# Final stage of a fused attention and expert kernel: six of its norms computed on ScalarE and VectorE instead of GpSimd, with two small moves on TensorE

## The chip, the cores and the metric

The program runs on one core of one Trainium2 chip. The metric is the device time of one execution in microseconds. Engines go by the profile's names: PE (TensorE), DVE (VectorE), ACT (ScalarE), POOL (GpSimd), SP (SyncE, which issues DMAs).

## What is computed

Tokens x of shape (32, 64, 128), a context of the same shape and a mask pass through four residual blocks, all in float32:

```
x = x + autocorrelation_attention(norm(x), ctx)     # rfft, top 4 delays of 64
x = x + experts(norm(x))                            # 8 experts, top 2, capacity 512
x = x + norm_g0_beta0(attention(norm(x), ctx, mask) @ Wo + bo)
x = x + norm(x) @ sum_k(weights[k] * W[ids[k]]).T + bias
norm(v) = (v - mean) / sqrt(var + 1e-5)
```

An expert is gelu(rows @ w1 + b1) @ w2 + b2 on the rows sent to it, and each token adds its two experts' rows, times its two gates.

## The kernel before, in words

The 2048 tokens are 16 tiles of 128, worked in 8 groups of 2 tiles (PER = 2, LAST = 7). Each engine has its own list of instructions, written out by hand; engines wait for each other by semaphores, and a queue does nothing out of its order. DVE's `drain()` makes an instruction wait until those before it have finished.

*First stage* (`sweep`): the first attention, group by group, with later steps lagging behind. Step k of PE's loop also turns x1 of group k - 4 into `bank[7]` (L968) and multiplies it with the gate's weights (L920), the logits lying in the same bank behind the turned tile; ACT copies both out (L692, L665). PE turns a group only once the logits of the group before are copied out. DVE ranks the logits and builds, with PE, POOL and ACT, a table `row_of` that says which token's row is in which slot of which expert.

*Experts*: POOL gathers each expert's 512 rows from DRAM with four indirect DMAs (L555) into one of two buffers. PE turns them (`turn_rows`, L1050; expert 0's in two halves, L1056), runs the first layer (L1073; expert 0's L1062), and the second (L1083) in 4 chunks c of the hidden columns behind ACT's gelu (L749). `expert(e)` turns the rows of expert e + 1 between its own first and second layer. DVE copies the next w1 (L1437), does `side_work(e)`, long instructions over all tiles among them (L1465 to L1485), and adds the bias (L1507); SP writes the result rows to DRAM.

*Final stage*: POOL gathers each tile's result rows (`gather(t)`, two indirect DMAs, L576), 5 tiles ahead (AHEAD), and between the gathers, once per group, raises variances to the power -0.5 (`deviations`, L583). One such call takes up to three rows of two columns: the norm of x2 of group k (row 0), of the attention's result of group k - 2 (row 1), of x3 of group k - 3 (row 2). DVE's loop over k = 0..6 does, in order: `gated_rows(k)` (the two gated sums of a tile, L1523, a drain between first and second experts), then with those norms `scaled_scores(k-1)` (L1535) and `attended(k-3)` (L1546), `peak` (L1541), sums (L1554, L1558), `scaled_eps(k-2)` (L1566), moments (L1562), `finished(k-4)` (L1585, which makes the output), and the variances (L1574, L1570, L1577), the last of which lets POOL start. PE turns and multiplies in `scores`, `turn_x3`, `turn_p`, `adapter`, `weighted`; ACT's loop is `squared(k-2)`, `turned_x2(k)`, `turned_x3(k-3)`, `exponentials(k-1)`, `offset_x3(k-3)`, `turned_p(k-1)`. Group 7 and the steps that lag are written out behind the loops; their norms come from POOL too.

## Time and profile before

| | us |
|---|---|
| median of 3 runs | 227.31 |
| lowest, highest | 225.22, 227.93 |
| the profiled execution | 225.59 |
| its span, first to last instruction | 223.5 |
| busy: PE, DVE, POOL, ACT | 180.5, 140.6, 127.0, 112.6 |

The profile is one execution; its times count from the span's start. The first gather of the final stage is issued at 154.77 us, so a third of the span is that stage.

### The profile page before, as it was taken

To read this page: it belongs to the slowest core of one execution; us is meant where nothing else is said; L and a number is where in the kernel's file an instruction comes from. 1 tells how busy PE (TensorE), PEld (TensorE's weight loads), DVE (VectorE), ACT (ScalarE), POOL (GpSimd) and SP (SyncE) were. 2 spreads that over 40 slices of the span, in tenths; PEclk is the share of its full clock that TensorE was granted. 3 is DMA by queue.
4 is the path that set the end of the run, shared out by engine and by line. 5 is a ranking of instruction groups with operands and counts; after the bars stand their busy time and mean duration, and the time that the engine had idled before them with its cause. 6 is when DMAs were issued, how large, how long until landed. Compare 5 with 4: busy or idle time off the path is not lost.

```text
span 223.5 us, 4106 instructions
## 1 busy us (share of the span) xinstructions
PE 180.5 (81%) x1133; PEld 141.3 (63%) x1133; DVE 140.6 (63%) x604; ACT 112.6 (50%) x313; POOL 127.0 (57%) x140
## 2 busy tenths in 40 slices
PE   7888899998898878599999999990058876777970
PEld 2577799997886766387668766870045554455750
DVE  4776788999877895276465443251245577778771
ACT  2478889876434696515533553333013455444730
POOL 5223015455567367778787778502777787884330
PEclk9999999999999999999999999996555699999998
DMA  6958994000000001113222233111211111221011
GB/s 213 278 115 299 322 266 186 26 23 26 25 23 28 26 0 47 50 36 94 82 54 78 82 94 94 47 48 48 58 47 47 47 50 35 64 68 35 26 47 47
DMA packets 19768, 18.35 MB, mean 82 GB/s; under 512 B 2544, under 2 KB 16166, under 8 KB 19622
## 3 DMA queue, kind: packets, MB, share of 16 engines
q1 hardware_dynamic: 17370, 13.40, 19.7%
q0 software_dynamic: 2368, 4.73, 8.1%
q8 instruction: 8, 0.13, 0.3%
q14 instruction: 10, 0.08, 0.1%
q10 hardware_dynamic: 12, 0.00, 0.0%
HBM read 13.93 MB, written 4.19 MB: 81 GB/s over the span
## 4 chain that ended last, share of the span: by engine, by line
PE 44%; POOL 21%; issue 11%; DVE 10%; ACT 5%; DMA 3%; DVEq 2%; SPq 0%; POOLq 0%; ACTq 0%
POOL y_all L576 13%; PE bank L1083 13%; PE bank L1073 11%; POOL rstd L583 3%; PE bank L849 3%; POOL h_g L545 2%; PE bank L949 2%; PE bank L1062 2%; PE bank L897 2%; POOL xh_g L537 1%; PE bank L1050 1%; DMA xr_g<-expert_rows_in,row_of 1%; DMA expert_rows_out<-y_g 1%; PE bank L898 1%; PE bank L909 1%
## 5 line engine op out<-in xcount | busy, mean ns | idle before, releaser
L555 POOL DMA_INDIRECT xr_g<-expert_rows_in,row_of x32 | 37.6, 1174 | 12.3 <-issue 9.1
L576 POOL DMA_INDIRECT y_all<-expert_rows_out,from_slot x32 | 30.7, 960 | 19.9 <-DMA expert_rows_out<-y_g 11.2
L749 ACT ACTIVATE h_g<-bank,cols 128x512 f32<-128x512 f32 x32 | 21.7, 687 | 30.4 <-PE bank L1073 29.6
L1083 PE MATMUL bank<-w_all,h_g 128*128 (+1 forms) x256 | 29.9, 275 | 0.0
L1083 PEld LDWEIGHTS bank<-w_all,h_g 128*128 128x128 f32 x256 | 29.3, 192 | 0.5 <-issue 0.5
L1073 PE MATMUL bank<-xrT_g,w_g 128*128 128x512 f32 x56 | 25.2, 592 | 0.0
L531 POOL TENSOR_TENSOR rstd<-ve,cst 128x2 f32<-128x2 f32 x8 | 5.7, 714 | 27.3 <-DVE ve L1357 27.3
L1523 DVE SCALAR_TENSOR_TENSOR x_all<-y_all,gate,x_all 128x128 f32<-128x128 f32 x32 | 10.3, 349 | 16.0 <-DMA y_all<-expert_rows_out,from_slot 15.4
L583 POOL TENSOR_TENSOR rstd<-ve,cst 128x2 f32<-128x2 f32 (+2 forms) x13 | 12.9, 993 | 9.9 <-DVE ve L1577 7.0
L1437 DVE COPY w_g<-w_all 128x512 f32<-128x512 f32 x8 | 3.4, 426 | 21.0 <-PE bank L1073 15.3
L1073 PEld LDWEIGHTS bank<-xrT_g,w_g 128*128 128x128 f32 x56 | 10.1, 190 | 10.0 <-issue 9.8
L1118 PE MATMUL bank<-cst,x_all 128*128 128x128 f32 x16 | 4.2, 351 | 14.5 <-DVE x_all L1523 14.3
L537 POOL TENSOR_SCALAR xh_g<-x_all,mv,rstd 128x128 f32<-128x128 f32 x16 | 13.0, 822 | 1.4 <-DMA expert_rows_in<-xh_g 0.6
L1118 PEld LDWEIGHTS bank<-cst,x_all 128*128 128x128 f32 x16 | 2.0, 165 | 17.3 <-issue 11.5
L1507 DVE TENSOR_TENSOR y_g<-bank,b_b 128x512 f32<-128x512 f32 x8 | 5.5, 692 | 9.4 <-PE bank L1083 9.4
L1173 PE MATMUL bank<-vw_all,pT_g 128*128 128x256 f32 x32 | 9.7, 428 | 1.4 <-ACT pT_g L810 1.4
L567 POOL DMA_INDIRECT a_rows<-in_L_ffn_W,a_idx x8 | 9.0, 1126 | 2.4 <-issue 2.4
L1131 PE MATMUL bank<-kT_all,x2T_g 128*128 128x128 f32 x32 | 6.6, 341 | 4.3 <-DVE q_g L1535 4.3
L781 ACT ACTIVATE x2T_g<-bank 128x256 f32<-128x256 f32 x8 | 3.1, 383 | 13.9 <-PE bank L1118 13.7
L1131 PEld LDWEIGHTS bank<-kT_all,x2T_g 128*128 128x128 f32 x32 | 5.5, 244 | 6.9 <-ACT x2T_g L781 4.3
L512 POOL TENSOR_TENSOR rstd<-ve,power 128x2 f32<-128x2 f32 (+2 forms) x4 | 4.1, 1018 | 10.3 <-DVE ve L1231 10.3
L773 ACT ACTIVATE qk_g<-bank 128x128 f32<-128x128 f32 x16 | 4.3, 273 | 9.2 <-PE bank L1173 9.2
(256 smaller groups left out, 506.0 us busy)
## 6 DMA issues: line engine op xcount, KB each, us to landing
w_all<-in_L_ffn_w SPq DMA_DIRECT2D x1, 2048.0 KB, 10.4
expert_rows_out<-y_g SPq DMA_DIRECT2D x8, 256.0 KB, 2.3
mask_i<-in_mask_Bx1xS_ik SPq DMA_DIRECT2D x1, 1024.0 KB, 7.1
expert_rows_in<-xh_g SPq DMA_DIRECT2D x8, 128.0 KB, 1.8
out<-fin_g SPq DMA_DIRECT2D x8, 128.0 KB, 1.8
ctx_all<-in_ctx SPq DMA_DIRECT2D x1, 768.0 KB, 7.6
cst<-in_constants SPq DMA_DIRECT2D x1, 640.0 KB, 4.4
x_all<-in_x SPq DMA_DIRECT2D x2, 256.0 KB, 3.5
```

Of the source, the lines that this page charges most:

```text
L537: last = pool.tensor_scalar(xh2_g[:, t, :], x1_all[:, i, :], mv2[:, i, 0:1], rstd2[:, i:i + 1], ALU.subtract, ALU.mult)
L555: pool.indirect_dma_start(out=xr_g[:, e % 2, c, :], out_offset=None, in_=xbuf, in_offset=bass.IndirectOffsetOnAxis(ap=row_of[:, e * SC + c ...
L567: pool.indirect_dma_start(out=a_rows[:, i, :], out_offset=None, in_=WA.rearrange("a o d -> (a o) d"), in_offset=bass.IndirectOffsetOnAxis( ...
L576: pool.indirect_dma_start(out=y_all[:, t, k, :], out_offset=None, in_=ybuf, in_offset=bass.IndirectOffsetOnAxis(ap=from_slot[:, k, t:t + 1 ...
L583: pool.tensor_tensor(rstd3[:, slot, rows, :], ve3[:, slot, rows, :], neghalf[:, 0:3 * PER].rearrange("p (n t) -> p n t", n=3)[:, rows, :], ...
L749: act.activation(h_g[:, c, :], bank[1 + c][:, :], ACT.Gelu, bias=cols36[:, bass.ds(HC * e + c, 1)]).then_inc(s_gelu, 1)
L849: pe.matmul(bank[7][:, :].rearrange("p (a b) -> p a b", b=P), ones16[:], ones16[:].unsqueeze(1).to_broadcast([P, 4, P]), start=True, stop= ...
L1073: pe.matmul(bank[1 + c][:, :], w1_g[:, c * P:(c + 1) * P], xrT_g[:], start=True, stop=True).then_inc(s_f1, 1)
L1083: last = pe.matmul(bank[6][:, s * D:(s + 1) * D], h_g[:, c, s * P:(s + 1) * P], w2_all[:, bass.ds(e, 1), c, :].rearrange("p a d -> p (a d) ...
L1131: last = pe.matmul(bank[7][:, t * P:(t + 1) * P], x2T_g[:, t * P:(t + 1) * P], kT_all[:, PER * g + t, :], start=True, stop=True)
L1173: last = pe.matmul(bank[4 + 2 * (g % 2)][:, 2 * t * D:2 * (t + 1) * D], pT_g[:, t * P:(t + 1) * P], vw_all[:, PER * g + t, :, :].rearrange ...
L1523: last = v.scalar_tensor_tensor(out=x1_all[:, i, :], in0=y_all[:, i, k, :], scalar=gate[:, k, i:i + 1], in1=x1_all[:, i, :], op0=ALU.mult, ...
```

## The change

1. The norms of slots 0 to 5 (SEEDED = 6) leave POOL. ACT's `seeds(k)`, at the end of its loop's step k, makes a first guess of var^-0.5: Exp with a scale and a bias on the variance's bits read as an integer, which is a rough logarithm; then Square of that guess, times a half. DVE refines it in two Newton steps, five instructions: `lack` between the two halves of `gated_rows`, then `nearer`, `square_nearer`, `last_lack` and `deviation` with a drain behind each, ahead of `scaled_scores`. `scaled_eps` moves up among them, and the x2 variance becomes the last of a step.
2. POOL issues all 32 gathers in one go; each tile has its own semaphore. Only the seven norms from slot 6 on stay on POOL.
3. In the first stage the logits of groups 4 to 7 go to `bank[3]` instead of `bank[7]`, so PE turns the next group without waiting for their copy-out. Instead the logits wait for the copy-out of what lay in `bank[3]`, and the keys and values behind the stage wait for the last logits.
4. In expert 0 the turning of expert 1's rows moves from ahead of the second layer to its middle, behind chunk 1.

```diff
@@ gpsimd
-            for t in range(AHEAD):
+            for t in range(TILES):
                 gather(t)
 
-            for k in range(LAST):
-                deviations(k + 1, k, slice(0, 3 if k > 2 else 2 if k == 2 else 1))
-                for t in range(PER * k + AHEAD, min(PER * k + AHEAD + PER, TILES)):
-                    gather(t)
-
+            for k in range(SEEDED, LAST):
+                deviations(k + 1, k, live_rows(k))
             deviations(LAST + 1, LAST, slice(0, 2))
@@ scalar
+            def seeds(k):
+                rows = live_rows(k)
+                act.wait_ge(s_var3, k + 1)
+                act.activation(near3[:, k, rows, :], ve3[:, k, rows, :].bitcast(I32), ACT.Exp,
+                               bias=seed_bias, scale=SEED_SCALE).then_inc(s_near3, 1)
+                act.wait_ge(s_near3, k + 1)
+                act.activation(half3[:, k, rows, :], near3[:, k, rows, :], ACT.Square, scale=0.5 ** 0.5
+                               ).then_inc(s_half3, 1)
...
                 if k > 0:
                     turned_p(k - 1)
+                if k < SEEDED:
+                    seeds(k)
@@ tensor
                 if on(k, 5):
                     pe.wait_ge(s_xT2_ev, j - 4)
+                    if k == GROUPS + 1:
+                        pe.wait_ge(s_w2_ev, 1)
+                    elif k > GROUPS + 1:
+                        pe.wait_ge(s_logit_ev, j - 5)
                     for t in range(PER):
-                        last = pe.matmul(bank[7][:, GC + t * EXPERTS:GC + (t + 1) * EXPERTS],
+                        last = pe.matmul(logit_bank(k)[:, GC + t * EXPERTS:GC + (t + 1) * EXPERTS],
                                          xT2_g[:, t * P:(t + 1) * P], wgc[:], start=True, stop=True)
...
-                        pe.wait_ge(s_logit_ev, j - 4)
+                        pe.wait_ge(s_logit_ev, min(j, GROUPS) - 4)
...
             pe.wait_ge(s_w3_ev, 1)
+            pe.wait_ge(s_logit_ev, GROUPS)
...
-                if nth is not None:
+                if nth is not None and not first:
                     turn_rows(e + 1, next_half, nth)
                 if not first:
                     pe.wait_ge(s_y, e)
                 for c in range(HC):
+                    if first and c == HC // 2:
+                        turn_rows(e + 1, next_half, nth)
                     pe.wait_ge(s_gelu, HC * e + c + 1)
@@ vector
+            def lack(k):
+                rows = live_rows(k)
+                v.wait_ge(s_half3, k + 1)
+                v.scalar_tensor_tensor(out=lack3[:, rows, :], in0=half3[:, k, rows, :], scalar=-NEAR,
+                                       in1=ve3[:, k, rows, :], op0=ALU.mult, op1=ALU.mult)
...
             for k in range(LAST):
-                gated_rows(k)
+                gated_rows(k, between=k - 1 if k > 0 else None)
                 if k > 0:
-                    v.wait_ge(s_rstd3_ok, k)
+                    nearer(k - 1)
+                    v.drain()
+                    square_nearer(k - 1)
+                    if k > 1:
+                        scaled_eps(k - 2)
+                    v.drain()
+                    last_lack(k - 1)
+                    v.drain()
+                    deviation(k - 1)
+                    v.drain()
                     scaled_scores(k - 1)
...
-                if k > 1:
-                    scaled_eps(k - 2)
                 v.drain()
...
-                last = variance_x2(k)
                 if k > 2:
-                    last = variance_x3(k - 3)
-                last.then_inc(s_var3, 1)
+                    variance_x3(k - 3)
+                variance_x2(k).then_inc(s_var3, 1)
```

`live_rows(k)` gives rows 0 to 0, 1 or 2 as above, and `logit_bank(k)` gives `bank[3]` for k > 8, else `bank[7]`.

POOL's program from the adapter's gathers on, before; y_all is the tile's gathered rows, rstd a norm:

```order
L576 DMA y_all<-expert_rows_out,from_slot 128x128 x10
L583 TENSOR_TENSOR rstd<-ve,cst 128x2
...
L583 TENSOR_TENSOR rstd<-ve,cst 128x4
L576 DMA y_all<-expert_rows_out,from_slot 128x128 x4
L583 TENSOR_TENSOR rstd<-ve,cst 128x6
...
L576 DMA y_all<-expert_rows_out,from_slot 128x128 x2
```

And the same place in the changed kernel:

```order
L593 DMA y_all<-expert_rows_out,from_slot 128x128 x32
L600 TENSOR_TENSOR rstd<-ve,cst 128x6
L600 TENSOR_TENSOR rstd<-ve,cst 128x4
L600 TENSOR_TENSOR rstd<-ve,cst 128x2
L600 TENSOR_TENSOR rstd<-ve,cst 128x4
L600 TENSOR_TENSOR rstd<-ve,cst 128x2 x3
```

The six norms that stood between gathers are gone, and nothing holds up the 32 gathers.

DVE's loop of the final stage, step k = 4, before; q_g is the scaled scores, x_all out of y_all the gated sum, out of bank the attended rows:

```order
L1523 SCALAR_TENSOR_TENSOR x_all<-y_all,gate,x_all 128x128 x4
L1535 SCALAR_TENSOR_TENSOR q_g<-bank,rstd,penalty 128x128 x2
L1546 SCALAR_TENSOR_TENSOR x_all<-bank,rstd,ctx_all 128x128 x2
L1541 TENSOR_REDUCE nmax<-q_g 128x2
L1554 BN_STATS st<-x_all 128x6 x2
L1558 BN_STATS st<-x_all 128x6 x2
L1566 SCALAR_TENSOR_TENSOR eps<-psums 128x2
L1562 BN_AGGR mv<-st 128x2 x4
```

The same step in the changed kernel:

```order
L1580 SCALAR_TENSOR_TENSOR x_all<-y_all,gate,x_all 128x128 x2
L1552 SCALAR_TENSOR_TENSOR lack<-half,ve 128x6
L1580 SCALAR_TENSOR_TENSOR x_all<-y_all,gate,x_all 128x128 x2
L1557 SCALAR_TENSOR_TENSOR nearer<-lack,near 128x6
L1562 TENSOR_TENSOR half<-nearer 128x6
L1625 SCALAR_TENSOR_TENSOR eps<-psums 128x2
L1566 SCALAR_TENSOR_TENSOR lack<-half,ve 128x6
L1571 SCALAR_TENSOR_TENSOR rstd<-lack,nearer 128x6
L1594 SCALAR_TENSOR_TENSOR q_g<-bank,rstd,penalty 128x128 x2
L1605 SCALAR_TENSOR_TENSOR x_all<-bank,rstd,ctx_all 128x128 x2
```

Five small instructions stand ahead of the scores, one of them inside the gated sum, and eps has moved up among them.

PE's program in expert 0, before; xrT_g is the turned rows, xr_g the gathered ones, h_g the hidden values:

```order
L1056 MATMUL bank<-cst,xr_g 128x128 x2
L1062 MATMUL bank<-xrT_g,w_g 128x256 x4
L1056 MATMUL bank<-cst,xr_g 128x128 x2
L1062 MATMUL bank<-xrT_g,w_g 128x256 x4
L1050 MATMUL bank<-cst,xr_g 128x128 x4
L1083 MATMUL bank<-w_all,h_g 128x128 x16
```

And in the changed kernel:

```order
L1086 MATMUL bank<-cst,xr_g 128x128 x2
L1092 MATMUL bank<-xrT_g,w_g 128x256 x4
L1115 MATMUL bank<-w_all,h_g 128x128 x8
L1080 MATMUL bank<-cst,xr_g 128x128 x4
L1115 MATMUL bank<-w_all,h_g 128x128 x8
```

The four transposes of expert 1's rows now stand behind the first 8 matmuls of the second layer.

## Rows read from the trace of the kernel before

**Rows 1.** The page: lines with the largest shares of the chain that ended last

```profile
POOL y_all L576 13%; PE bank L1083 13%; PE bank L1073 11%; POOL rstd L583 3%; PE bank L849 3%; POOL h_g L545 2%; PE bank L949 2%; PE bank L1062 2%; PE bank L897 2%; POOL xh_g L537 1%; PE bank L1050 1%; DMA xr_g<-expert_rows_in,row_of 1%; DMA expert_rows_out<-y_g 1%; PE bank L898 1%; PE bank L909 1%
```

**Rows 2.** Timeline of POOL: start us, us busy, line, operation [idle before <-releaser]

```profile
154.77 0.94 POOL L576 DMA_INDIRECT y_all<-expert_rows_out,from_slot  x1 [11.19 <-DMA expert_rows_out<-y_g]
...
174.94 0.96 POOL L576 DMA_INDIRECT y_all<-expert_rows_out,from_slot  x1 [0.30 <-issue]
...
189.91 0.94 POOL L576 DMA_INDIRECT y_all<-expert_rows_out,from_slot  x1 [0.30 <-issue]
190.88 1.40 POOL L583 TENSOR_TENSOR rstd<-ve,cst 128x6 f32<-128x6 f32 x1
192.48 1.01 POOL L576 DMA_INDIRECT y_all<-expert_rows_out,from_slot  x1 [0.19 <-issue]
...
200.18 0.96 POOL L576 DMA_INDIRECT y_all<-expert_rows_out,from_slot  x1 [0.30 <-issue]
```

**Rows 3.** Timeline of DVE in the final stage

```profile
177.41 1.07 DVE L1523 SCALAR_TENSOR_TENSOR x_all<-y_all,gate,x_all 128x128 f32<-128x128 f32 x3 [1.47 <-DMA y_all<-expert_rows_out,from_slot]
179.52 0.61 DVE L1535 SCALAR_TENSOR_TENSOR q_g<-bank,rstd,penalty 128x128 f32<-128x128 f32 x2 [1.04 <-POOL rstd L583]
...
182.74 0.35 DVE L1523 SCALAR_TENSOR_TENSOR x_all<-y_all,gate,x_all 128x128 f32<-128x128 f32 x1
...
185.94 0.61 DVE L1535 SCALAR_TENSOR_TENSOR q_g<-bank,rstd,penalty 128x128 f32<-128x128 f32 x2 [1.25 <-POOL rstd L583]
...
189.67 1.40 DVE L1523 SCALAR_TENSOR_TENSOR x_all<-y_all,gate,x_all 128x128 f32<-128x128 f32 x4
192.32 0.61 DVE L1535 SCALAR_TENSOR_TENSOR q_g<-bank,rstd,penalty 128x128 f32<-128x128 f32 x2 [1.25 <-POOL rstd L583]
...
194.65 0.14 DVE L1566 SCALAR_TENSOR_TENSOR eps<-psums 128x2 f32<-128x2 f32 x1
194.87 0.38 DVE L1562 BATCH_NORM_AGGREGATE mv<-st 128x2 f32<-128x6 f32 x4
...
196.19 0.16 DVE L1574 TENSOR_TENSOR ve<-squares,eps 128x2 f32<-128x2 f32 x1 [0.44 <-issue]
196.27 0.16 DVE L1570 TENSOR_SCALAR ve<-mv 128x2 f32<-128x2 f32 x1
...
202.43 1.30 DVE L1523 SCALAR_TENSOR_TENSOR x_all<-y_all,gate,x_all 128x128 f32<-128x128 f32 x4
```

**Rows 4.** Timeline of PE and its weight loads (PEld) in experts 0 and 1

```profile
94.94 0.63 PE L1050 MATMUL bank<-cst,xr_g 128*128 128x128 f32 x4 [1.76 <-issue]
95.41 3.74 PE L1083 MATMUL bank<-w_all,h_g 128*128 128x128 f32 x32
...
102.00 0.14 PEld L1050 LDWEIGHTS bank<-cst,xr_g 128*128 128x128 f32 x1 [0.25 <-DMA xr_g<-expert_rows_in,row_of]
102.42 0.60 PE L1050 MATMUL bank<-cst,xr_g 128*128 128x128 f32 x4
```

**Rows 5.** Timeline of POOL's gathers for experts 2 and 3, and DVE beside them

```profile
99.35 0.94 POOL L555 DMA_INDIRECT xr_g<-expert_rows_in,row_of  x1 [0.30 <-issue]
...
103.09 1.39 POOL L555 DMA_INDIRECT xr_g<-expert_rows_in,row_of  x1 [0.30 <-issue]
...
104.79 2.60 POOL L555 DMA_INDIRECT xr_g<-expert_rows_in,row_of  x1 [0.30 <-issue]
...
103.14 1.23 DVE L1468 TENSOR_SCALAR y_all<-y_all 128x2048 f32<-128x2048 f32 x1
104.28 2.29 DVE L1470 TENSOR_TENSOR penalty<-penalty,y_all 128x2048 f32<-128x2048 f32 x1
```

**Rows 6.** Timeline: last logits copied out, DVE's ranking of them, ACT's turned_p(2)

```profile
70.63 0.18 ACT L665 ACTIVATE lg_all<-bank 128x16 f32<-128x16 f32 x1
...
71.80 0.22 DVE L1271 MAX8 ranked<-lg_all 128x8 f32<-128x8 f32 x2
...
182.89 0.38 ACT L810 ACTIVATE pT_g<-bank 128x256 f32<-128x256 f32 x1 [0.26 <-PE bank L1156]
```

More of the change, by code:

```diff
@@ L48 @@
 HALF = CAP // 2
-AHEAD = 5
+SEEDED = 6
+SEED_SCALE = -0.5 * float(np.log(2.0)) / 2 ** 23
+SEED_BIAS = 0.5 * float(np.log(2.0)) * 126.957
+NEAR = 1.000166
 ADAPTERS, PICKS = 32, 8
@@ L90, in constants @@
     small[:, 16] = np.arange(P)
+    small[:, 17] = SEED_BIAS
     small[:, 32:48] = -0.5
@@ L129, in build @@
         lane = small[:, 16:17]
+        seed_bias = small[:, 17:18]
         neghalf = small[:, 32:48]
@@ L262, in build @@
         squares = sb("squares", [P, 2, PER])
+        near3 = sb("near3", [P, SEEDED, 3, PER])
+        half3 = sb("half3", [P, SEEDED, 3, PER])
+        nearer3 = sb("nearer3", [P, 3, PER])
+        lack3 = sb("lack3", [P, 3, PER])
         square_g = qk_g
@@ L410, in build @@
         s_xr_in = [sem(f"s_xr_in{i}") for i in range(2)]
-        g_in = [sem(f"s_gather{i}") for i in range(AHEAD + 1)]
+        g_in = [sem(f"s_gather{i}") for i in range(TILES)]
         def tiles(t, g):
@@ L434, in kv_banks, with logit_bank, live_rows @@
                     (bank[0], bank[1]), (bank[7], bank[6]), (bank[2], bank[3]), (bank[5], bank[4]))[j]
+        def logit_bank(k):
+            return bank[3] if k > GROUPS else bank[7]
+        def live_rows(k):
+            return slice(0, 3 if k > 2 else 2 if k == 2 else 1)
         def on(k, lag):
@@ L665, in step @@
                     act.activation(tiles(lg_all, j - 5),
-                                   bank[7][:, GC:GC + PER * EXPERTS].rearrange("p (t e) -> p t e", t=PER),
+                                   logit_bank(k)[:, GC:GC + PER * EXPERTS].rearrange("p (t e) -> p t e", t=PER),
                                    ACT.Copy).then_inc(s_logit_ev, 1)
@@ L1526, in gated_rows @@
                     if k == 0:
+                        if between is not None:
+                            lack(between)
                         v.drain()
```

35 lines of the change are left out of this document (26 added, 9 removed).

## The prediction

> **What bounds the kernel now.** I read first the chain of work that ended last [rows 1]: beside PE's matmuls, 13% of the span is one line of POOL, L576, the gathers of the experts' result rows, and another 3% is L583, POOL's power that makes the final stage's norms. The diff edits that stretch, so I went to POOL's timeline there [rows 2]. The first gather is issued at 154.77 us and the last, the 32nd, at 200.18. A gather holds POOL for 0.94 and the next starts 0.30 later: 1.25 each. Where a norm stands between them the distance is 2.57 (189.91 to 192.48), the norm on 6 columns itself being 1.40. Four gathers and one norm make a group's period on POOL: 3 x 1.26 + 2.57 = 6.35.
>
> Then DVE's timeline of the same stretch [rows 3]. Scores of one group start at 185.94, of the next at 192.32: 6.38, POOL's period. Before them DVE sits idle 1.25 us for L583. Without this wait its own work is 6.38 - 1.25 = 5.13 per full group (groups 4 to 6 of the loop), waits for its own pipe included. So POOL sets the pace, but DVE is only 1.25 behind it. That is the number that matters: the change takes work from the engine that bounds and gives it to the one that is nearly as busy.
>
> Third, PE in the first two experts [rows 4]: it stands still 1.76 us before it turns the second expert's rows (94.94).
>
> **Norms: POOL's side.** Six powers leave the gathers' way, all up to group 5. If the gathers run through at 1.2475, the last is issued 31 x 1.2475 = 38.7 after the first instead of 45.4. Group k's last rows are then there 1.2475 x (4k + 3) + 2.5 after the first issue; the 2.5 is from 174.94 (16th gather) to 177.41, where DVE starts on it [rows 2, 3]. The period of landings is 5.0.
>
> **Norms: DVE's side.** In place of the idle time come five small instructions and their drains. The first (lack) goes between the two halves of the gated sum, where a drain stood already: 0.08, the distance of 196.19 and 196.27, two small ones without a drain. The four others each need the one before. L1566 and L1562, two small ones with a drain between them, start 0.22 apart (194.65, 194.87) [rows 3]. So 4 x 0.22 = 0.88, and 0.07 since scaled_eps now stands among them, less the 0.05 by which starts overlap ends: 0.9. Scores thus start 0.9 after the gated sum instead of 1.25, and scaled_eps no longer stands later, -0.07. A full group on DVE: 5.13 + 0.08 + 0.9 - 0.07 = 6.05. That is above the landings' 5.0, so DVE becomes what sets the pace and the gathers' gain beyond it is lost.
>
> The seeds on ScalarE are not in the trace. From one side: a small copy there takes 0.18 [rows 6]; two in a row with a semaphore each way are about 0.5 behind the variance, and DVE is busy 0.7 with the first half of the gated sum, so they cost nothing. From the other: seeds(k) stands behind turned_p(k-1). In group 3 that ends at 182.89 + 0.38 = 183.27, when the variance was out since 182.74 [rows 3, 6]; the seeds are ready at 183.8, DVE wants them at 183.4: a wait of 0.35. In groups 4 to 6 DVE has 0.6 more work (finished), and ScalarE is done at about the same time as the variance: 0.1 each, to which I hold; a dead stop of 1.0 per group, twice the pair's time, is the bad end. Nothing below zero: the five instructions replace a wait that is at most 1.25.
>
> **Turning of the second expert.** Half of expert 0's second layer (8 pairs, half of 3.74) now stands ahead of the turning and fills the 1.76, so PE reaches expert 1's first layer some 1.7 earlier. But the next turning, at 102.42, needs the third expert's rows. Their last gather is issued at 99.35 [rows 5] and lands 2.5 later, at 101.85; the weight load at 102.00 is even released by it [rows 4]. POOL's gathers there don't wait for PE, so that moment stays. PE waits there 1.2 and keeps 0.4. After that: the fourth expert's turning is wanted at 109.4. DVE's long instructions of side_work(1) (L1468, L1470) follow expert 1's first layer, so they come 1.7 earlier and on other gathers. The trace has a gather of 2.60 under L1470's 2.29, ending 0.8 after it, and one of 1.39 beside L1468 [rows 5]. Shifted, the fourth expert's second gather ends behind L1468 at 102.8, the third behind L1470 at 105.7, the last is issued at 106.0 and lands at 108.5, 0.9 in time. So 0.4 stays, range 0 to 0.5.
>
> The Trainium skill's page "SBUF — State Buffer" (section "Who interferes with whom") says that an exclusive lock decides this, that copies and tensor_scalar on VectorE can keep GpSimd from writing descriptors while it infers that tensor_tensor does not. The trace differs for tensor_tensor: the gather under L1470 took 2.60 where others take 0.94 [rows 5]. By the page's rule the fourth expert's rows would land at about 107 and the 0.4 be safer still; by the rows there is 0.9 to spare. The sum is 0.4 by either, the chance of a second late turning differs.
>
> **Logits' bank.** PE no longer waits for the copy-out of the logits before it turns the next group; that brings the last logits about 0.35 forward. They are copied out at 70.63 + 0.18, while DVE, which ranks them in order, starts on the last group only at 71.80 [rows 6]. It has 1 us in hand, so this is worth nothing; where it made keys_values(0) wait, the rank matmul has more slack than that. Zero, range -0.1 to +0.2.
>
> **Sum**, against the profiled execution's 225.59 (span 223.5, 2.09 around it). First gather at 154.77 - 0.4 = 154.37. Group 3's rows: 154.37 + 15 x 1.2475 + 2.5 = 175.58. Gated sum's last three 1.07 and lack 0.08, Newton 0.9: scores at 177.65. From scores to the next group it was 182.74 - 179.52 = 3.22 [rows 3], now 3.15: 180.8. Groups 4, 5, 6 each: gated 1.40, lack 0.08, seeds late, Newton 0.92, the rest 189.67 - 185.94 = 3.73 less 0.07: 6.06, plus the seeds' 0.35, 0.1, 0.1: 18.73. Group 7 starts at 199.5 against 202.43 [rows 3]: 2.9 earlier, of which 0.4 from the experts. From there everything, POOL's six powers too, is as before. 225.59 - 2.9 = 222.7. The profiled run lies 1.72 under the median of the three shown (225.22 to 227.93), so a median after may lie at 222.7 to 224.4. I take 223.5.
>
> **Rivals.**
> *A: only POOL's pace counts.* If DVE's small instructions vanished beside other work, group 7's rows would decide: 154.37 + 31 x 1.2475 + 2.5 = 195.5, its gated sum over 1.07 later at 196.6 instead of 202.43 + 1.30 = 203.73: 7.1 us, 218.5. For it speaks that POOL sets the pace today; against it that DVE's own 5.13 is above 5.0 before anything is added. Half of it (drains cost 0.1 instead of 0.22, expert gap comes back whole) would give 220.5.
> *B: the change's pieces are worth nothing.* Waits of 0.6 per group for the seeds, and the 0.4 lost to a late turning: 225 to 227, no change.
> *C: slower.* ScalarE's order is the mechanism: seeds(k) blocks it until the variance, and squared, turned_x2 and the exponentials queue behind; if their delay then holds turned_p, the seeds of the next group are later still, and each round DVE waits. Place: lack, behind the first half of the gated sum. It takes 0.8 in each of 4 groups to eat 2.9; from there it is slower, at 1.3 per group by 4 x 1.3 - 2.9 = 2.3: 227.9. To be slower by 4.5 it takes 1.85 per group. Against it: ScalarE gets nothing but two instructions of 0.18 per group, and the wait for the variance falls where its next step needs PE's weighted matmuls, which end later still.
>
> **How the numbers follow.** Forecast 66% (221 to 226), A whole or half 20%, B 9%, C 5%. Within 2% (4.5 us, about what a measurement of this kernel can tell from no change) lies the forecast but for its best end, and B; faster by over 2% are A and that best end, 0.24; slower by over 2% is C's far end with what I don't see, 0.04. Range 220.3 to 226.5: half of A and B are in, C and whole A out.
>
> **What would show it.** Gathers 32 in a row at 1.25, the last issued near 193; DVE's group period near 6.1 with no idle time but up to 0.35 before lack; scores of group 6 about 0.9 after its gated sum; PE idle about 1.2 before L1050 of the third expert and no longer before the second's. Wrong if DVE's period falls near 5.0, or if lack waits more than 0.5 in each group.

## The result, and the profile of the changed kernel

| | before | after |
|---|---|---|
| median of 20 runs | 225.99 (224.91 to 227.93) | 225.16 (224.23 to 225.50) |
| profiled execution | 225.59 | 224.81 |
| its span | 223.5 | 222.9 |

The ratio is 0.9957, its 95% interval 0.9936 to 0.9977: faster by 0.4%, where I had forecast 1.7%. (The 1.7% are 223.5 against 227.31, the median of the three runs I had; against the 225.99 of all twenty, 223.5 would be 1.1%.) The median lies inside the range, but only because the range takes in rival B; of the forecast gain of 2.9 us it has 0.8. (Seven of before's 20 runs lie between 227.12 and 227.93, a group of their own; none of after's does.)

The chain of the page, of after:

```profile
PE bank L1115 11%; PE bank L1103 9%; POOL xr_g L572 5%; POOL y_all L593 3%; POOL h_g L562 2%; PE bank L978 2%; DMA biasf<-in_L_xattn_bk 2%; PE bank L922 2%; POOL xh_g L554 1%; PE bank L1205 1%; DMA xr_g<-expert_rows_in,row_of 1%; ACT p_g L819 1%; PE bank L1080 1%; DVE x_all L1605 1%; DVE x_all L1580 1%
```

The result rows' gathers (L593 now) had 13% of the chain [rows 1] and have 3%: POOL no longer sets the final stage. What is new is POOL's L572 with 5%: the gathers of the *experts'* rows, in the middle of the program. POOL's timeline of the final stage:

```profile
154.70 0.94 POOL L593 DMA_INDIRECT y_all<-expert_rows_out,from_slot  x1 [11.18 <-DMA expert_rows_out<-y_g]
...
193.47 0.94 POOL L593 DMA_INDIRECT y_all<-expert_rows_out,from_slot  x1 [0.30 <-issue]
```

The 32 gathers run through at 1.25 and end 6.7 earlier than before (200.18, [rows 2]), as predicted. DVE's timeline of the same stretch, the columns as in [rows 3]; L1580 is the gated sum, L1552 lack, L1557 nearer, L1562 its square, L1566 the last lack, L1571 the deviation, L1594 the scores:

```profile
175.62 0.73 DVE L1580 SCALAR_TENSOR_TENSOR x_all<-y_all,gate,x_all 128x128 f32<-128x128 f32 x2
177.50 0.16 DVE L1552 SCALAR_TENSOR_TENSOR lack<-half,ve 128x4 f32<-128x4 f32 x1 [1.14 <-ACT half L805]
177.74 0.61 DVE L1580 SCALAR_TENSOR_TENSOR x_all<-y_all,gate,x_all 128x128 f32<-128x128 f32 x2
178.27 0.16 DVE L1557 SCALAR_TENSOR_TENSOR nearer<-lack,near 128x4 f32<-128x4 f32 x1
178.50 0.18 DVE L1562 TENSOR_TENSOR half<-nearer 128x4 f32<-128x4 f32 x1
178.60 0.15 DVE L1625 SCALAR_TENSOR_TENSOR eps<-psums 128x2 f32<-128x2 f32 x1
178.82 0.16 DVE L1566 SCALAR_TENSOR_TENSOR lack<-half,ve 128x4 f32<-128x4 f32 x1
179.06 0.17 DVE L1571 SCALAR_TENSOR_TENSOR rstd<-lack,nearer 128x4 f32<-128x4 f32 x1
179.38 0.61 DVE L1594 SCALAR_TENSOR_TENSOR q_g<-bank,rstd,penalty 128x128 f32<-128x128 f32 x2 [0.15 <-issue]
...
182.54 0.61 DVE L1580 SCALAR_TENSOR_TENSOR x_all<-y_all,gate,x_all 128x128 f32<-128x128 f32 x2
183.59 0.17 DVE L1552 SCALAR_TENSOR_TENSOR lack<-half,ve 128x6 f32<-128x6 f32 x1 [0.44 <-ACT half L805]
...
185.46 0.61 DVE L1594 SCALAR_TENSOR_TENSOR q_g<-bank,rstd,penalty 128x128 f32<-128x128 f32 x2 [0.15 <-issue]
...
187.95 0.62 DVE L1621 BATCH_NORM_AGGREGATE mv<-st 128x2 f32<-128x6 f32 x4
...
189.41 0.63 DVE L1580 SCALAR_TENSOR_TENSOR x_all<-y_all,gate,x_all 128x128 f32<-128x128 f32 x2
190.11 0.17 DVE L1552 SCALAR_TENSOR_TENSOR lack<-half,ve 128x6 f32<-128x6 f32 x1
...
191.99 0.61 DVE L1594 SCALAR_TENSOR_TENSOR q_g<-bank,rstd,penalty 128x128 f32<-128x128 f32 x2 [0.15 <-issue]
...
195.66 0.61 DVE L1580 SCALAR_TENSOR_TENSOR x_all<-y_all,gate,x_all 128x128 f32<-128x128 f32 x2
...
201.90 1.30 DVE L1580 SCALAR_TENSOR_TENSOR x_all<-y_all,gate,x_all 128x128 f32<-128x128 f32 x4
```

Three things are to be seen. From group 4 on DVE never waits for a gather; its groups start 6.87, 6.25 and 6.24 apart (182.54, 189.41, 195.66, 201.90), so DVE is what sets the pace, as forecast. Lack waits for ScalarE's seeds, 1.14 in group 3. And group 7 starts at 201.90, only 0.53 before its old 202.43 [rows 3]; from there to the end it is 21.0, as before. Groups are counted here by DVE's loop: its group 3 waits for seeds(2), which stand behind turned_p(1) in ScalarE's list. The prediction's "in group 3" speaks of seeds(3), for which DVE's group 4 waits, and its 0.35 is entered there in the sum. What ScalarE did before the wait of 1.14:

```profile
175.94 0.19 ACT L819 ACTIVATION_READ_ACCUMULATOR p_g<-q_g,nmax 128x1 f32 x1
176.66 0.38 ACT L833 ACTIVATE pT_g<-bank 128x256 f32<-128x256 f32 x1 [0.53 <-PE bank L1188]
176.94 0.29 ACT L802 ACTIVATE near<-ve,cst 128x4 f32<-128x4 int32 x1
177.26 0.20 ACT L805 ACTIVATE half<-near 128x4 f32<-128x4 f32 x1
```

The last variance is out before 175.8 (DVE has gone on to the gated sum at 175.62). The exponentials end at 176.13, then ScalarE stands 0.53 for PE's turning of the probabilities, copies it (turned_p), and only then makes the seeds. The third expert's turning, in PE's timeline:

```profile
102.29 0.66 PE L1080 MATMUL bank<-cst,xr_g 128*128 128x128 f32 x4 [1.66 <-DMA xr_g<-expert_rows_in,row_of]
```

It stood at 102.42 [rows 4]: of the 1.7 won at the second expert's turning, 0.13 is left. In the chain of waits, the piece before it is the last gather, issued 99.10, with 3.14 until the rows are used:

```profile
97.29 1.50 POOL xr_g L572
99.10 3.14 DMA xr_g<-expert_rows_in,row_of
```

**Where the forecast and group 7 part.** Forecast for its start was 199.53, measured 201.90: 2.37 late.

| piece | forecast | measured | late |
|---|---|---|---|
| first gather | 154.37 | 154.70 | 0.33 |
| group 3: wait of lack | 0 | 1.14 | 1.14 |
| group 3: first gather to scores, without that wait | 23.28 | 23.54 | 0.26 |
| scores to group 4 | 3.15 | 3.16 | 0.01 |
| groups 4 to 6: waits of lack | 0.35 + 0.1 + 0.1 | 0.44 + 0 + 0 | -0.11 |
| groups 4 to 6: gated sum to scores, without waits | 3 x 2.40 | 2.48 + 2.58 + 2.57 | 0.43 |
| groups 4 to 6: scores to next group | 3 x 3.66 | 3.95 + 3.67 + 3.67 | 0.31 |

So half of the miss is one wait. The experiments test it, the turning's 0.33 and the price of the small instructions.

### The profile page after: what moved, and what is told of

The parts are those of the page before. It is cut to its first block, busy times and chain, and to the rows that moved or that the text cites. A ratio compares the mean times of both kernels' runs of the same rounds, so it can differ in the third digit from the quotient of the medians.

```text
span 222.9 us, 4170 instructions
## 1 busy us (share of the span) xinstructions
PE 178.8 (80%) x1133; PEld 140.7 (63%) x1133; DVE 144.8 (65%) x634; ACT 115.6 (52%) x325; POOL 119.9 (54%) x134
## 4 chain that ended last, share of the span: by engine, by line
PE 39%; DVE 15%; POOL 13%; issue 11%; ACT 8%; DMA 6%; DVEq 5%; ACTq 0%; SPq 0%; POOLq 0%
PE bank L1115 11%; PE bank L1103 9%; POOL xr_g L572 5%; POOL y_all L593 3%; POOL h_g L562 2%; PE bank L978 2%; DMA biasf<-in_L_xattn_bk 2%; PE bank L922 2%; POOL xh_g L554 1%; PE bank L1205 1%; DMA xr_g<-expert_rows_in,row_of 1%; ACT p_g L819 1%; PE bank L1080 1%; DVE x_all L1605 1%; DVE x_all L1580 1%
## 5 line engine op out<-in xcount | busy, mean ns | idle before, releaser
L572 POOL DMA_INDIRECT xr_g<-expert_rows_in,row_of x32 | 37.5, 1173 | 12.2 <-issue 9.1
L593 POOL DMA_INDIRECT y_all<-expert_rows_out,from_slot x32 | 30.3, 946 | 20.6 <-DMA expert_rows_out<-y_g 11.2
L1580 DVE SCALAR_TENSOR_TENSOR x_all<-y_all,gate,x_all 128x128 f32<-128x128 f32 x32 | 10.2, 350 | 12.9 <-DMA y_all<-expert_rows_out,from_slot 12.3
L600 POOL TENSOR_TENSOR rstd<-ve,cst 128x2 f32<-128x2 f32 (+2 forms) x7 | 6.2, 885 | 16.0 <-DVE ve L1629 8.8
L628 ACT ACTIVATE xh_g<-x_all,nmr,rstd 128x128 f32<-128x128 f32 x16 | 7.0, 489 | 3.7 <-DVE nmr L1268 3.7
```

Source lines behind the costliest of these rows:

```text
L572: pool.indirect_dma_start(out=xr_g[:, e % 2, c, :], out_offset=None, in_=xbuf, in_offset=bass.IndirectOffsetOnAxis(ap=row_of[:, e * SC + c ...
L593: pool.indirect_dma_start(out=y_all[:, t, k, :], out_offset=None, in_=ybuf, in_offset=bass.IndirectOffsetOnAxis(ap=from_slot[:, k, t:t + 1 ...
L600: pool.tensor_tensor(rstd3[:, slot, rows, :], ve3[:, slot, rows, :], neghalf[:, 0:3 * PER].rearrange("p (n t) -> p n t", n=3)[:, rows, :], ...
L628: last = act.activation(xh_g[:, t, :], x_all[:, bass.ds(PER * j + t, 1), :].rearrange("p a d -> p (a d)"), ACT.Identity, bias=nmr1[:, bass ...
L1580: last = v.scalar_tensor_tensor(out=x1_all[:, i, :], in0=y_all[:, i, k, :], scalar=gate[:, k, i:i + 1], in1=x1_all[:, i, :], op0=ALU.mult, ...
```

## Experiments

Each was compared with runs of before on the same chip. The runs of before fall into two groups, near 225.5 and near 227.4, and its median in these sets lies anywhere from 225.23 to 227.24, so beside the median I read the profile: E is the time from the first gather of the result rows to group 7 on DVE (47.66 before, 47.20 after). It leaves out what happened up to the end of the experts. Five profiles of kernels with the final stage of after (after and experiments 1, 2, 7, 8) have 47.1 to 47.5, so a difference in E of under 0.4 says nothing.

**1 and 2. Each small move undone.**

```diff
-                if nth is not None and not first:
+                if nth is not None:
                     turn_rows(e + 1, next_half, nth)
...
-                    if first and c == HC // 2:
-                        turn_rows(e + 1, next_half, nth)
```

> The changed kernel with expert 1's rows turned ahead of expert 0's second layer again. Theory (the turning gives 0.1 us, because PE then waits 1.66 us for the third expert's rows, which in the changed kernel land late beside the write of expert 0's result): first gather of the final stage 0.0 to 0.2 us later than the changed kernel's 154.70, span 222.9 to 223.2, PE idle about 1.7 before expert 1's turning. Rival (the turning is worth its 1.76, or the 0.4 of the prediction, and something else costs it): 0.4 us or more later.

Measured: 224.63 (224.19 to 226.59), ratio 0.9949 (0.9914 to 0.9984). Undoing the turning costs nothing in the median. But three of the 12 runs lie at 226.3 to 226.6, and the profiled one is among them. Its granted clock by stretches, and PE's timeline there:

```profile
95.00:100.00 5.00, 5.00 (x32) 5.00 (x31) 3.15 (x11) 0.60 (x1) 4.08 (x4) 0.66 0.15 40
```

```profile
94.81 0.85 PE L1080 MATMUL bank<-cst,xr_g 128*128 128x128 f32 x4 [2.02 <-issue]
95.46 5.19 PE L1113 MATMUL bank<-w_all,h_g 128*128 128x128 f32 x32
```

(Columns of the first: busy time and count of PE, PEld, DVE, ACT, POOL, then the granted clock.) Behind the idle time of 2.02 the clock is down to 0.66 in the mean, and the 32 matmuls of the second layer take 5.19 instead of 3.74 [rows 4]: 1.45 lost. So this profile can't answer what was expected of it (first gather at most 0.2 later): its first gather comes at 156.28, 1.58 later, and most of that is the clock. In the other executions of this kernel that stretch was not recorded.

```diff
-            return bank[3] if k > GROUPS else bank[7]
+            return bank[7]
```

> The changed kernel with all logits in bank 7 and the old waits. Theory (DVE ranks the last group 1 us after its logits are copied out): row_of and the first expert gather (83.27 in the changed kernel) move by less than 0.1 us, span unchanged within 0.2. Rival (the earlier transposes matter): first expert gather 0.3 us later.

Measured (with the waits of before put back): 224.68 (223.37 to 225.72), ratio 0.9934 (0.9902 to 0.9967); E 47.3. The median shows no loss, as forecast. The profile doesn't decide: the experts' first gather comes at 83.55 instead of 83.27, the 0.3 that the rival asked for, but in the profiles of eleven kernels whose program up to there is that of after it lies anywhere from 82.67 to 83.84.

**3. The mirror: before, with the turning alone moved.**

```diff
-                if nth is not None:
+                if nth is not None and not first:
                     turn_rows(e + 1, next_half, nth)
...
+                    if first and c == HC // 2:
+                        turn_rows(e + 1, next_half, nth)
```

> The kernel before with only the move of expert 1's turning. Theory (its worth is not in the usual run but in the runs near 227 us, where PE's 1.76 us of standing still ends with the granted clock at half behind it, as the profile of a_no_turn shows at 95 to 100 us): first gather within 0.2 us of 154.77, usual runs as before (225.3 to 225.9), but none or few of those near 227, of which the kernel before has 8 in 29. Rival (the dip has another cause): as many runs near 227.

Measured: 225.46 (224.50 to 226.68), ratio 0.9970 (0.9943 to 0.9996). Of the 28 runs of before beside it, 8 lie at 226.98 or above; of its 12 none does. With run 1 this points to the moved turning as what took the group at 227 away (it fills the idle time before which the clock can fall), worth nothing in most runs. It is not shown: no execution of before from that group was profiled. Nor does the profile of this kernel show a gain: its first gather comes at 155.93, not within 0.2 of 154.77 as expected, 0.77 of it because the experts start later (84.08 instead of 83.31), the rest because PE waits 1.99 for the third expert's rows.

**4. ScalarE's order.** seeds(1) to seeds(3), for which DVE's groups 2 to 4 wait, ahead of turned_p of the group before.

```diff
+                if 0 < k <= 3:
+                    seeds(k)
                 if k > 0:
                     turned_p(k - 1)
-                if k < SEEDED:
+                if k < SEEDED and not 0 < k <= 3:
                     seeds(k)
```

> The changed kernel, ScalarE computes seeds(k) ahead of turned_p(k-1) for k = 1, 2, 3. Theory (DVE's waits of 0.39, 1.14 and 0.44 us before lack come from turned_p standing ahead in ScalarE's queue while PE is at half clock): the waits go to 0.1, 0.1 to 0.2 and 0.1, group 7's gated sum starts 1.0 to 1.5 us earlier than 201.90, span 221.4 to 221.9. Rival (the waits only move: the later turned_p holds PE and with it DVE elsewhere; or landings bind): less than 0.5 us.

Measured: 223.42 (222.44 to 224.67), ratio 0.9876 (0.9827 to 0.9925), E 45.9. ScalarE and DVE in group 3:

```profile
176.07 0.28 ACT L802 ACTIVATE near<-ve,cst 128x4 f32<-128x4 int32 x1
176.38 0.20 ACT L805 ACTIVATE half<-near 128x4 f32<-128x4 f32 x1
176.69 0.38 ACT L833 ACTIVATE pT_g<-bank 128x256 f32<-128x256 f32 x1
```

```profile
176.18 0.35 DVE L1582 SCALAR_TENSOR_TENSOR x_all<-y_all,gate,x_all 128x128 f32<-128x128 f32 x1 [0.56 <-DMA y_all<-expert_rows_out,from_slot]
176.62 0.16 DVE L1554 SCALAR_TENSOR_TENSOR lack<-half,ve 128x4 f32<-128x4 f32 x1
```

The seeds fill the 0.53 in which ScalarE stood still, turned_p isn't put off (21.80 behind the first gather, 21.96 in after), and no lack waits for ScalarE in any group. This is the largest single miss, undone: 1.3 in E. Behind it the landing of group 3's rows decides (0.56).

**5. POOL's relief taken back.** Six powers of 6 columns whose result nobody reads, between the gathers.

```diff
             for t in range(TILES):
                 gather(t)
+                if t in (4, 6, 8, 10, 12, 14):
+                    pool.tensor_tensor(idle3[:, t // 2 - 2, :], row_id[:, 0:3 * PER], neghalf[:, 0:3 * PER], ALU.pow)
```

> The changed kernel, with six powers on 6 columns put back between POOL's gathers at the old places, on constants, their results unused and nobody waiting for them. Theory (DVE, not POOL, sets the pace from group 3 on, so freeing POOL of these 8 us gave nothing beyond the wait it removed): last gather near 202 as in the kernel before less a little, group 7's gated sum at most 0.8 us later than 201.90, span 222.9 to 223.7. Rival (the gathers' earlier landing is what the change's gain rests on): 2 us or more later.

Measured: 227.20 (225.56 to 228.05), ratio 1.0048 (1.0019 to 1.0078); E 49.4. The loop is 2.2 longer, where I had expected at most 0.8. DVE's timeline says where:

```profile
177.26 0.39 DVE L1583 SCALAR_TENSOR_TENSOR x_all<-y_all,gate,x_all 128x128 f32<-128x128 f32 x1 [1.84 <-DMA y_all<-expert_rows_out,from_slot]
...
183.66 0.38 DVE L1583 SCALAR_TENSOR_TENSOR x_all<-y_all,gate,x_all 128x128 f32<-128x128 f32 x1 [0.74 <-DMA y_all<-expert_rows_out,from_slot]
```

And before, in the same place of group 4:

```profile
183.65 1.04 DVE L1523 SCALAR_TENSOR_TENSOR x_all<-y_all,gate,x_all 128x128 f32<-128x128 f32 x3 [0.56 <-DMA y_all<-expert_rows_out,from_slot]
```

I had compared periods of the late groups, where DVE is the bound either way. The relief pays in groups 2 to 4, where DVE still has little to do and waits for rows. But its size can't be read off the 2.2, for the test asks more of POOL than the change took away. Its six powers are all on 6 columns and take 8.5 together; those of before, on 2, 2, 4, 6, 6 and 6 columns, take 6.7, and all of the difference lies ahead of group 4. The first gather is at 153.35 here and at 154.77 in before, so group 4's last rows are there 30.3 behind it instead of 28.9: about 1.4 of the 2.2 are the test's own. My estimate for landings at the pace of before is an E of 49.35 - 1.43 = 47.9. By it the relief is worth about 0.7, within what I had expected, and the seeds, the waits for them and the Newton steps take 0.2 to 0.3 of it back (47.9 against 47.66). A run with the old powers was not made, so both are estimates.

The profiled execution (225.62) lies 1.6 under the median. Its experts' first gather comes 0.60 earlier than in after, and from there to the results' first gather it takes 70.7 instead of 71.4; with that the median's 227.2 is after's 225.2 and the 2.2 of E.

**6. The Newton steps' price.** The second step left out (three instructions of each group; the norms are less exact).

```diff
-                v.scalar_tensor_tensor(out=nearer3[:, rows, :], in0=lack3[:, rows, :], scalar=1.5 * NEAR,
+                v.scalar_tensor_tensor(out=rstd3[:, k, rows, :], in0=lack3[:, rows, :], scalar=1.5 * NEAR,
...
-                    v.drain()
-                    square_nearer(k - 1)
...
-                    last_lack(k - 1)
-                    v.drain()
-                    deviation(k - 1)
-                    v.drain()
```

> The changed kernel without the second Newton step (square_nearer, last_lack and deviation are left out, the norms of slots 0 to 5 are the result of one step). Theory (DVE sets the pace and each of the small instructions costs its 0.235 with its drain): 0.7 us less in each of the last 4 groups, 2.6 to 3.0 in all, until the landings' 5.0 per group bind: group 7's gated sum 44.2 to 44.6 after the first gather. Rival (PE's or ScalarE's round sets the pace): under 1 us.

Measured: 221.54 (221.12 to 222.17), ratio 0.9806 (0.9762 to 0.9851); E 44.2. Over groups 3 to 6, where DVE decides, 3 x 4 instructions at the 0.235 between two starts of the chain above make 2.8; E fell by 3.0. Each small dependent instruction on DVE is paid in full.

**7. The write of the first result rows.** SP starts it only after the third expert's rows are turned.

```diff
+            sp.wait_ge(s_xrT, 4)
             with sp.Fori(0, EXPERTS) as e:
                 sp.wait_ge(s_y, e + 1)
```

> The changed kernel, with the write of expert 0's result rows held until the third expert's rows are turned. Theory (that write, now earlier, runs beside the third expert's last gather and makes it land 3.1 instead of 2.5 us after its issue): PE's wait before the third expert's turning falls from 1.66 to about 1.1, first gather of the final stage 0.4 to 0.6 us earlier than 154.70. Rival (the late landing has another cause): no change.

Measured: 224.20 (223.37 to 224.98), ratio 0.9926 (0.9894 to 0.9958), E 47.5. The chain of waits has `98.86 3.10 DMA xr_g<-expert_rows_in,row_of` where after has 3.14. That looks as if the rows took as long without a write beside them, but both count from the start of the gather on POOL, and here it is the last gather, not the third, that one of DVE's long instructions holds up (1.50 instead of 0.94). The last gather and its use on PE here, and the use in after:

```profile
98.86 1.50 POOL L573 DMA_INDIRECT xr_g<-expert_rows_in,row_of  x1 [0.30 <-issue]
101.99 0.42 PEld L1081 LDWEIGHTS bank<-cst,xr_g 128*128 128x128 f32 x4 [0.88 <-DMA xr_g<-expert_rows_in,row_of]
```

```profile
102.28 0.42 PEld L1080 LDWEIGHTS bank<-cst,xr_g 128*128 128x128 f32 x4 [2.48 <-DMA xr_g<-expert_rows_in,row_of]
```

From the gather's end to the use it is 1.63 here (100.36 to 101.99) and 2.24 in after (100.04 to 102.28), where SP issues the write at 99.45. The other profiles agree: 2.2 to 2.5 in all seven in which the write is issued 0.35 behind the last gather's start (after, 2, 3, 4, 6, 10, 11), at most 1.7 in before, where it is issued 0.70 behind it, and 1.5 to 1.6 in 5, 9 and 12, where it comes only when the gather has ended. So the write beside the last gather is the likely cause of about 0.6, as expected. It is not isolated: in 5, 7, 9 and 12 the last gather is also the one that DVE holds up. Nor does the time show it: from the experts' first gather to the results' it is 70.7, but 5 has 70.7 without this edit. In both, PE came to the second expert's turning 0.9 later than in after, its granted clock having fallen to 0.50 to 0.62 at 84 to 86.

**8. POOL's queue in the experts.** The gather of the adapter's bias rows stood between the second and the third expert's gathers; it goes behind all of them.

```diff
-                if e == 1:
-                    pool.wait_ge(s_ad_in, 64)
-                    pool.wait_ge(s_aidx, 1)
-                    pool.indirect_dma_start(out=b_sel[0:PICKS, :], out_offset=None, in_=bA,
...
+            pool.wait_ge(s_ad_in, 64)
+            pool.wait_ge(s_aidx, 1)
+            pool.indirect_dma_start(out=b_sel[0:PICKS, :], out_offset=None, in_=bA,
```

> The changed kernel with one gather moved on POOL: the one that fetches the adapter's bias rows (0.89 at 93.54, 1.25 with the gap behind it) stands no longer between the second and the third expert's gathers but behind all the experts' rows. It asks whether PE's wait before the third expert's turning (1.66 in the changed kernel's profile, at 102.29) is set by POOL's place in its row of gathers, as my prediction had it. If it is: the third expert's last gather is issued near 97.85 instead of 99.10, lands near 100.9, PE waits there 0.4 instead of 1.66, and all that follows comes 1.2 earlier: first gather of the result rows near 153.5, group 7 near 200.7, median near 224.0 (ratio to before 0.991). Rival, that the wait is set by the DMA traffic itself (the rows land about 3.1 behind the issue whatever is asked, and later when issued beside the first expert's result write): turning stays within 0.4 of 102.3 and the median within 0.4 of the changed kernel's 225.16. A second rival, that the gain is eaten later by another expert's turning or by DVE in the final stage: turning near 101.1 but first gather within 0.3 of 154.7.

Measured: 223.39 (222.43 to 224.83, 4 runs), ratio 0.9869 (0.9797 to 0.9941). PE in this kernel:

```profile
98.43 3.17 PE L1102 MATMUL bank<-xrT_g,w_g 128*128 128x512 f32 x7
101.43 0.60 PE L1079 MATMUL bank<-cst,xr_g 128*128 128x128 f32 x4
```

PE doesn't wait before the turning at all, and E stays at 47.3. From the experts' first gather (83.39; after 83.27) to the results' first gather (153.8; after 154.70) it is 70.4 instead of 71.4. Part of the vanished wait is chance: in this execution too PE came 0.9 late to the second expert's turning (12.4 behind the experts' first gather, 11.5 in after). In kernel 9 below, which has the same edit and where PE came in time, the stretch is 69.6. So POOL's row of gathers has a hold on that turning, as the prediction had it; short was its 2.5 for the landing.

**9. Both repairs together** (the edits of 4 and 8).

> The changed kernel with the two edits that meet the two largest misses of the prediction: ScalarE's seeds of groups 1 to 3 ahead of its copy of the turned probabilities of the group before, and the adapter's bias gather behind the experts' gathers on POOL. If the two misses are apart from each other (the first gather 1.2 earlier, near 153.5; first gather to group 7 45.9 as with the seeds alone), group 7 starts at 199.4 and the median is 223.42 - 1.2 = 222.2, ratio near 0.984. If they meet in one place, because the rows' landings and not the seeds decide in the early groups, or the clock falls differently, the gain over the seeds alone is under 0.5: 222.9 to 223.5.

Measured: 222.47 (221.54 to 223.09), ratio 0.9823 (0.9772 to 0.9874). The first gather comes at 152.7, but E is 47.0, not 45.9: most of the 1.3 of the seeds is gone. DVE and PE:

```profile
181.19 0.17 DVE L1553 SCALAR_TENSOR_TENSOR lack<-half,ve 128x6 f32<-128x6 f32 x1 [0.74 <-ACT half L804]
...
187.91 0.17 DVE L1553 SCALAR_TENSOR_TENSOR lack<-half,ve 128x6 f32<-128x6 f32 x1 [0.29 <-ACT half L804]
```

```profile
175.16 2.07 PE L1206 MATMUL bank<-vw_all,pT_g 128*128 128x256 f32 x4 [0.47 <-ACT pT_g L832]
```

New waits for seeds in groups 4 and 5, and PE's weighted sums of group 1 (175.16) at 2.07 instead of 1.13. In after the like ones at 177.10 took 1.13.

**10 and 11. The clock.** First 40 matmuls on constants before the first scores.

```diff
+            for i in range(40):
+                pe.matmul(bank[7][:, :].rearrange("p (a b) -> p a b", b=P), ones16[:],
+                          ones16[:].unsqueeze(1).to_broadcast([P, 4, P]), start=True, stop=True)
```

> The changed kernel, with 40 matmuls on constants ahead of the final stage's first scores, so that PE doesn't stand still from 151 to 162 us. Theory (the waits before lack of 0.39 and 1.14 us in groups 2 and 3 are ScalarE queueing behind a PE at 1.2 GHz): clock 1.00 throughout 155 to 175, the waits fall to at most 0.1 and 0.5, group 7's gated sum 0.7 to 1.1 us earlier after the first gather than the changed kernel's 47.2. Rival (the clock is beside the point): 47.2 within 0.2.

Measured: 224.73 (223.49 to 225.88), ratio 0.9946 (0.9915 to 0.9978); E 47.1, waits before lack 0.37, 1.02, 0.42. The granted clock was 1.00 from 150 to 160, but 0.50 from 165 to 170 again: it didn't hold where the question was. So 52 of them, and 10, 8 and 5 behind the scores of groups 0 to 2:

```diff
+            keep_clock(52)
...
                 scores(k)
+                if k < 3:
+                    keep_clock((10, 8, 5)[k])
```

> The changed kernel with matmuls on constants in PE's idle time, into a bank that nothing reads then: 52 before the first scores and 10, 8 and 5 behind the scores of groups 0, 1 and 2. It asks what the low granted clock (0.50 from 155 to 175 in the changed kernel's profile) costs. If the clock is what delays the copy turned_p and with it the seeds in groups 2 to 4 (theory: PE's turning and weighted matmuls take 1.13 instead of 2.07 and 0.44 instead of 0.69 at full clock, so turned_p ends earlier): granted clock 1.00 from 155 to 175, the waits before lack (0.39, 1.14, 0.44) fall to under 0.2 in sum, group 7 about 1.2 to 1.6 earlier behind the first gather (47.20 becomes 45.6 to 46.0), median near 223.8. Rival, that the waits come from the order of ScalarE's instructions and not from PE's speed: the clock is full, yet lack still waits 0.8 or more in group 3, and the distance stays within 0.4 of 47.2; median 224.7 to 225.3.

Measured: 225.37 (223.86 to 225.78), ratio 0.9940 (0.9902 to 0.9979); E 47.3. The clock was 1.00 all through, yet lack waits 0.80, 0.89 and 0.44. By itself that speaks for ScalarE's order and against the clock. But the 8 stood ahead of PE's turning of the probabilities (ScalarE stood 1.38 before turned_p, 0.78 in after), so group 2's wait is partly made by the test. In group 3 it put the copy off by 0.2 (0.74 idle instead of 0.53), in group 4 by nothing (0.26 both). Taken off, 0.7 of group 3's 1.14 and all of group 4's 0.44 stay at full clock: most of these waits is ScalarE's order. The rest of group 3's I can't divide between clock and test.

**12. The clock, where it matters.** Kernel 9, with matmuls on constants only where PE would stand still.

```diff
+            keep_clock(52)
...
                 scores(k)
+                if k < 3:
+                    keep_clock((10, 2, 2)[k])
...
                     weighted(k - 1)
+                if k == 1:
+                    keep_clock(3)
```

> The kernel with both edits (seeds first in groups 1 to 3, the adapter's bias gather late), and matmuls on constants where PE would stand still, so that none is ahead of a matmul that is ready: 52 before the first scores, 10 behind the scores of group 0, 2 behind those of groups 1 and 2, 3 behind the weighted sums of group 0. In a_clock such matmuls stood ahead of turn_p and delayed it (it ended at 172.2 instead of 170.9), so that run did not settle what the clock costs. Here the question is also why the two edits together gave 222.47 and not the 221.65 of their sum: lack waits 0.74 in group 4 and 0.29 in group 5 there, behind PE's weighted matmuls that took 2.07 at half clock until 178. Theory, the clock is the cause of both: granted clock 1.00 from 155 to 178, waits before lack under 0.3 in sum, first gather to group 7 at 45.9 or below instead of 47.0, median 221.3 to 221.7. Rival, the order of ScalarE and the rows' landings set these waits whatever the clock: 46.7 or more from first gather to group 7, median 222.2 to 222.8.

Measured: 221.77 (220.96 to 223.24), ratio 0.9828 (0.9770 to 0.9885), E 45.6. Group 4's lack, and PE's weighted sums:

```profile
179.98 0.17 DVE L1563 SCALAR_TENSOR_TENSOR lack<-half,ve 128x6 f32<-128x6 f32 x1
...
186.50 0.18 DVE L1563 SCALAR_TENSOR_TENSOR lack<-half,ve 128x6 f32<-128x6 f32 x1
```

```profile
174.10 1.13 PE L1212 MATMUL bank<-vw_all,pT_g 128*128 128x256 f32 x4 [0.52 <-ACT pT_g L832]
```

The clock windows of 9 and of 12 (granted clock in the third column from the end):

```profile
170.00:175.00 5.00, 4.30 (x14) 2.87 (x13) 3.69 (x19) 2.72 (x13) 3.77 (x4) 0.50 0.19 52
175.00:180.00 5.00, 4.84 (x19) 3.73 (x19) 4.15 (x23) 2.08 (x11) 3.77 (x4) 0.66 0.21 56
```

```profile
170.00:175.00 5.00, 3.99 (x21) 2.33 (x19) 3.84 (x20) 3.05 (x13) 3.78 (x4) 1.00 0.19 52
175.00:180.00 5.00, 3.79 (x23) 2.60 (x21) 4.30 (x25) 3.26 (x15) 3.78 (x4) 1.00 0.20 52
```

At full clock both waits are gone and E is 1.4 shorter, with the first gather at the same 152.7: the trace decides for the theory. The median (221.77) lies between the two expectations, and 222.47 and 221.77 come from different sets with overlapping ranges, so the gain in the median is not secured. Their ratios to before are the same (0.9823, 0.9828). Kernels 9 and 12 are the versions to keep: 2.7 and 3.4 under after's median, though from other sets of runs, and their slowest runs (223.09, 223.24) lie under the fastest of after (224.23).

## Why the prediction was wrong, point by point

- *POOL sets the pace before, DVE after.* Right: the gathers run through at 1.25, DVE never waits for rows from group 4 on, group 6's period is 6.24.
- *The seeds on ScalarE.* This is the step that failed. The prediction went through DVE's groups 4 to 6 (0.35, 0.1, 0.1; measured 0.44, 0, 0) and never looked at group 3, for which its sum went straight from landed rows to the gated sum and Newton's 0.9. Measured there: 1.14. The reason it gave for group 4, that seeds stand behind turned_p, holds harder in group 3. The variance is early there, as DVE has neither x3's statistics nor `finished` to do, while ScalarE's exponentials of the same group have only just ended and PE's turning must follow. Experiment 4 takes the wait away by order alone and returns 1.3. The general claim behind it was rival C's mechanism, priced as one that must grow; it need not grow to cost 1.1.
- *Newton's 0.9 and lack's 0.08.* The mechanism was right, the size off. Two starts are 0.235 apart, not 0.22, and the scores, which take the deviation as a scalar, start 0.32 behind it when it has 4 or 6 columns (0.25 when it has 2). From nearer to the scores it is 1.10 instead of 0.92. Lack costs 0.24, as the drain that stood there now waits for it too (183.59 to 183.83), but the gated sum around it takes 1.30 and not the forecast 1.40, so the two together are as forecast. In all it is 0.1 to 0.2 per group, 0.69 over groups 3 to 6 with what the landing of group 3 adds. Experiment 6 confirms that these instructions are paid in full.
- *Turning keeps 0.4.* It kept 0.13 at the third expert, and 0.07 at the first gather. The term has the last gather stay at 99.35 and land 2.5 later; it is issued at 99.10, and its rows are used 3.18 later. What the prediction left out is that the write of the first expert's result comes earlier too (SP issues it at 99.45; before at 100.05) and now meets that gather; experiment 7 and the other profiles point to it for 0.6 of the landing. With before's 2.65 the rows would have been there at 101.75, as forecast. Where to look was right: experiment 8 moves one gather and the wait is gone. The fourth expert's turning had its slack, as forecast.
- *Logits' bank at zero.* Nothing contradicts it (experiment 2).
- *Group 4's rest, 0.29 more than forecast* (3.95, where groups 5 and 6 have 3.67; of it 0.24 is L1621's 0.62 at 187.95 instead of 0.38): no experiment was made on it.
- *Rivals.* Whole A is excluded by DVE's period. B's price (225 to 227) covers what was measured, and both of its reasons are in it, waits for the seeds and the late turning (225.16 lies in B's span and also in the 221 to 226 of the forecast, but the mechanism is B's). It had asked for 0.6 in each group; one wait of 1.14 and two of 0.4 were enough with the small misses. C did not happen: the waits shrink from group 3 on. One sum of the rivals is wrong: half of A's 7.1 would give 222.0, not 220.5, and the lower end of the range, 220.3, hangs on it.

Open stays what makes the group of runs at 227 in before, though runs 1 and 3 point to a fallen clock behind PE's idle time at 94, what POOL's relief is worth by itself, and how much of the third expert's landing is the write's.

## What to carry to other kernels

When work goes from the bound engine to others, walk the *first* round in which the new wait stands, not only the steady ones: the producer's place in its own queue (here behind a copy that waits for PE) counts more than its two instructions of 0.3 and 0.2. Put such a pair where the engine stands still anyway. And when several engines are within 1 us of each other, a repair moves the bound and the clock's fall along with it: here the seeds' repair was worth 1.3 alone and 0.2 beside the other, until PE was kept busy.

## What the runs showed of the hardware

- After PE's idle time of 11.4 us the granted clock stayed at 0.50 (the level of 1.2 GHz) until about 175 in after, and in kernel 9 into the window from 175 to 180, though PE was busy 4.3 of 5 us in the window ahead. In kernel 9 that costs 1.4. To fill the long idle time alone (experiment 10) did not help: the clock was down again in the next groups.
- The gathers on POOL are held by more than one kind of DVE's long instructions. In after:

```profile
97.29 1.50 POOL L572 DMA_INDIRECT xr_g<-expert_rows_in,row_of  x1 [0.30 <-issue]
...
110.84 2.78 POOL L572 DMA_INDIRECT xr_g<-expert_rows_in,row_of  x1 [0.30 <-issue]
```

```profile
97.45 1.23 DVE L1497 TENSOR_SCALAR y_all<-mask_i 128x2048 f32<-128x2048 int32 x1
...
110.51 2.29 DVE L1505 TENSOR_TENSOR penalty<-penalty,y_all 128x2048 f32<-128x2048 f32 x1
```

The one ends 0.11 behind the tensor_scalar, the other 0.82 behind the tensor_tensor; 0.94 is the usual. The Trainium skill's page "SBUF — State Buffer" (section "Who interferes with whom") has tensor_scalar keep GpSimd from writing descriptors, and the trace agrees (1.50); it infers that tensor_tensor does not, and there the trace differs again, as in [rows 5] (2.78 here): the measurement decides, and both kinds have to be counted where a gather's landing is dated.
- Rows gathered by POOL were used 1.5 to 1.7 behind the end of the gather, and 2.2 to 2.5 behind it in the seven profiles in which SP had issued a write of 256 KB 0.35 behind the gather's start.
- A pair of seeds on ACT takes 0.52 from the first start to the second end (0.29 and 0.20, with a semaphore between), about what was taken for it.
